# A gated delta-rule layer on one core: two accumulator banks exchanged, and the gates of a new batch in two pieces on VectorE

### Which function is being tuned?

```python
xn = _layernorm(x)                                   # x: 8 batches x 512 tokens x 256
s = attn(xn)                                         # gated delta rule, 16 heads of 64
g = silu(ffn(xn))                                    # two layers of local attention and GEGLU
out = x + s * g

# attn:
q = silu(causal_dwconv(x @ Wq, 4 taps)); k, v likewise
q, k = rope(q), rope(k), each divided by its head's norm
beta = sigmoid(x @ bw + bb)
alpha = exp(-exp(A_log) * softplus(x @ gkw + gkb + dt_bias))
per token: o = q S + D (q.k) v;  S = alpha (S - beta k (k S)) + beta k v
o = (x @ Wg) * silu(rmsnorm(o)) ;  s = o @ Wo
```

### What does the change do?

1. `CV_BANK` becomes (3, 4, 2, 3, 2, 4). Convolution 4 now goes to bank 2 and waits until VectorE is done with convolution 2 (a count of 3 where it was 2). Convolution 5 goes to bank 4, with the wait it had. The first solve of a turn (`carried`, chunk 0) waits for five accumulated convolutions of the next item where it waited for six; the transposes of the scaled keys (`keys_T`, chunk 0) wait for six where they waited for five.
2. VectorE's `gates` is cut in two. The two bias additions stay behind conv 0. The rest (`gates_mid`, L1496 to L1508) moves behind the first part of the inversion (`substitute`), ahead of conv 2.
3. `gate_sums` on TensorE and `gates_end` on VectorE move from ahead of conv 3 to behind it. On ScalarE `gates_end` moves behind the first tap of conv 3 and the silu of conv 2.

No instruction is added or taken away in a turn, but the activation tables may be loaded at other places.

```diff
-CV_BANK = (3, 4, 2, 3, 4, 2)
+CV_BANK = (3, 4, 2, 3, 2, 4)
...
             if conv:
                 first_tap(i, s, 2)
+                first_tap(i, s, 3)
+                silu(i, 2)
             if gated is not None:
                 gates_end(gated)
-            if conv:
-                first_tap(i, s, 3)
-                silu(i, 2)
...
+        def gates_mid(nb):
             dve.wait_ge(zg_rdy, 1 + 2 * nb + 2)
-
             dve.wait_ge(eb_rdy, 1 + nb + 1)
...
             if sub:
                 substitute(sub[0])
+            if gated is not None:
+                gates_mid(gated)
             if conv:
                 conv_items(i, s, range(2, 3))
             if mid:
                 merge16_end(mid[0])
+            if conv:
+                conv_items(i, s, range(3, 4))
             if gated is not None:
                 gates_end(gated)
-            if conv:
-                conv_items(i, s, range(3, 4))
...
-                pe.wait_ge(cv_acc, 1 + val(i, 6, n - 2))
+                pe.wait_ge(cv_acc, 1 + val(i, 6, 3 if n == 4 else n - 2))
...
-                pe.wait_ge(cv_acc, 1 + val(i, 6, 5))
+                pe.wait_ge(cv_acc, 1 + val(i, 6, 6))
...
-                pe.wait_ge(cv_acc, 1 + val(min(i + 2, B * NG - 1) if isinstance(i, int) else i + 2, 6, 6))
+                pe.wait_ge(cv_acc, 1 + val(min(i + 2, B * NG - 1) if isinstance(i, int) else i + 2, 6, 5))
...
+            if conv_g:
+                conv(*conv_g, 3)
             if gated is not None:
                 gate_sums(gated)
-            if conv_g:
-                conv(*conv_g, 3)
```

More of the change, by code:

```diff
@@ L1716, in _ @@
         gates(0)
+        gates_mid(0)
         gates_end(0)
```

### What does the profiler show before the change?

How to read it: one execution, slowest core, us unless ns; L and a number is a source line. 1 busy time by engine, 2 the same in 40 slices (tenths; PEclk the granted TensorE clock), 3 DMA queues, 4 the chain that set the end, 5 groups by cost and what they waited for, 6 DMA issues and landing times.

```text
span 4365.7 us, 88936 instructions
## 1 busy us (share of the span) xinstructions
PE 3951.9 (91%) x31336; PEld 2670.1 (61%) x31336; DVE 2911.1 (67%) x6250; ACT 1871.6 (43%) x3972; POOL 1581.5 (36%) x1422
## 2 busy tenths in 40 slices
PE   5999999999999999578998998989989988989987
PEld 4555555555555555256766766767767766767675
DVE  3666666665656666488786877867867768768751
ACT  2444444443444444245444444444435435445431
POOL 2111111111111111146564655645555555646542
PEclk9999999999999999789898998998988899989976
DMA  2000000000000000211111111111111111111110
GB/s 103 1 16 1 16 1 16 1 16 1 16 1 16 1 16 1 74 30 25 30 21 36 32 20 47 25 38 24 33 38 20 32 39 28 24 36 32 20 39 6
DMA packets 299140, 105.72 MB, mean 24 GB/s; under 512 B 273265, under 2 KB 286833, under 8 KB 297841
## 3 DMA queue, kind: packets, MB, share of 16 engines
q1 hardware_dynamic: 298624, 99.24, 9.7%
HBM read 73.78 MB, written 25.95 MB: 23 GB/s over the span
## 4 chain that ended last, share of the span: by engine, by line
PE 37%; DVE 11%; issue 5%; ACT 4%; POOL 1%; DMA 0%; SPq 0%; DVEq 0%; POOLq 0%; ACTq 0%
PE d_ps L1855 6%; DVE d_acc L1522 4%; PE d_ps L2034 3%; PE d_ps L2049 3%; PE d_ps L1929 3%; PE d_ps L2068 3%; PE d_ps L1891 2%; PE d_ps L1944 2%; PE d_ps L1956 2%; PE d_ps L1833 2%; PE d_ps L1982 1%; PE d_ps L1908 1%; PE d_ps L1900 1%; PE d_ps L1870 1%; ACT d_acc L1292 1%
## 5 line engine op out<-in xcount | busy, mean ns | idle before, releaser
L231 POOL TENSOR_TENSOR f_qk<-f_m 128x512 f32<-128x512 f32 x128 | 162.3, 1273 | 1391.7 <-DVE f_m L416 1391.7
L1522 DVE SCALAR_TENSOR_TENSOR d_acc<-d_ps,d_cw,d_acc 128x511 f32<-128x511 f32 (+2 forms) x576 | 428.5, 744 | 116.3 <-ACT d_acc L1292 100.5
L1855 PE MATMUL d_ps<-d_xnT,d_wqkv 128*128 128x512 f32 x768 | 404.1, 653 | 0.5 <-DVE d_acc L1522 0.5
L316 ACT ACTIVATE f_pr<-f_sm,f_nb,f_qsc 128x256 f32<-128x256 f32 (+1 forms) x512 | 289.2, 566 | 160.8 <-DVE f_nb L453 158.9
L715 PE MATMUL f_ps<-f_m,f_w 128*128 128x512 f32 (+1 forms) x768 | 338.0, 594 | 14.5 <-DVE f_m L497 14.5
L1292 ACT ACTIVATE d_acc<-d_ps,d_cw 128x512 f32<-128x512 f32 x192 | 148.4, 774 | 350.1 <-PE d_ps L1855 349.2
L1159 POOL TENSOR_TENSOR d_qk<-d_m 128x512 f32<-128x512 f32 x128 | 162.1, 1266 | 302.5 <-DVE d_m L1533 297.3
L447 DVE CUSTOM_DVE_ANT_0 f_sm<-f_ps,f_mask 128x256 f32<-128x256 f32 (+1 forms) x512 | 179.8, 387 | 135.1 <-PE f_ps L621 129.5
L1164 POOL TENSOR_TENSOR d_rn<-d_ss,d_mhalf 128x8 f32<-128x8 f32 x128 | 221.0, 1726 | 127.8 <-DVE d_ss L1543 124.3
L715 PEld LDWEIGHTS f_ps<-f_m,f_w 128*128 128x128 f32 (+1 forms) x768 | 134.1, 178 | 214.7 <-issue 210.9
L646 PE MATMUL f_ps<-f_v,f_pT 128*128 128x64 f32 x1792 | 237.1, 273 | 19.3 <-DVE f_pT L461 19.3
(11 more groups left out here) (211 smaller groups left out, 9426.3 us busy)
## 6 DMA issues: line engine op xcount, KB each, us to landing
d_wqkv<-in_dwqkv SPq DMA_DIRECT2D x33, 768.0 KB, 4.6
blocks_scratch<-d_LT SPq DMA_DIRECT2D x128, 64.0 KB, 2.0
d_T<-inverse_scratch SPq DMA_DIRECT2D x128, 64.0 KB, 2.2
f_xin<-in_x SPq DMA_DIRECT2D x9, 512.0 KB, 4.3
d_xnT<-xnT_scratch SPq DMA_DIRECT2D x9, 512.0 KB, 6.5
xnT_scratch<-f_xT SPq DMA_DIRECT2D x8, 512.0 KB, 3.5
gate_scratch<-f_gate SPq DMA_DIRECT2D x8, 512.0 KB, 2.9
d_xnG<-xnT_scratch SPq DMA_DIRECT2D x8, 512.0 KB, 5.3
```

Of the source, the lines that this page charges most:

```text
L316: nc.scalar.activation(pr[:, u % AHEAD, j, k0:], sm[:, u % AHEAD, j, k0:], ACT.Exp, bias=nb[:, u % AHEAD, j:j + 1], scale=qsc[:, 0, w, h:h ...
L1522: V.scalar_tensor_tensor(out=a[:, k:], in0=ps[:, CV_BANK[n], 0:T - k], scalar=cw[:, X, s * CT + t, TAPS - 1 - k:TAPS - k], in1=a[:, k:], o ...
L1855: last = mm(ps[:, CV_BANK[n], :], wqkv[:, X, k, t * P:(t + 1) * P], xnT[:, k, :], start=k == 0, stop=k == KC - 1)
```

### What were the times without the change?

| | |
|---|---|
| median of 3 runs | 4372.28 us (4367.95 to 4373.02) |
| the profiled execution | 4367.48 us, its span 4365.7 us |
| TensorE matmuls busy | 3951.9 us (91%) |
| VectorE busy | 2911.1 us (67%) |
| ScalarE busy | 1871.6 us (43%) |
| GpSimd busy | 1581.5 us (36%) |
| mean granted TensorE clock | 0.932 of full speed |
| idle of L1522 (DVE d_acc) behind ACT L1292 | 100.5 us |
| idle of L1292 (ACT d_acc) behind PE L1855 | 349.2 us |

### Faster or slower?

Faster: a run takes 1.0% less time than it did.

The changed kernel takes 4325.82 us (median of 4 runs, 4320.44 to 4334.41) against 4372.4 for the kernel before (4 runs on the same chip): a ratio of 0.990, 95% interval 0.9886 to 0.9915. That is 46.6 us less, where 53 was forecast. Some lines have shifted by up to three: L1858 is `conv`, L1836 `g_proj`, L1959 `merge16_end`, L2037 the solve.

The account below looks back on a forecast made before the run. TensorE is busy 91% of the span, so only its idle or low-clock stretches could be won. Gates 48.3 plus banks 5 give 53 us off 4367.5, 4314.5; the runs' median is 4.8 higher, so 4319, range 4303 to 4343.

Parts of the forecast that it names:

- The wait for `Y`, 5.96 us: Gated tail, TensorE behind `g_proj`, waiting for VectorE's product: the 5.96 us wait shrinks to 0.3 us or nothing.
- Conv 2 on VectorE and the turn: Gated tail: conv 2 on VectorE starts 7.3 us earlier; with 0.8 more, the turn falls from 78.6 to 70.5 us.
- The five moved operations: VectorE, behind `substitute` and ahead of conv 2: all five take 1.5 us with gaps; a GpSimd hold was left out.
- The low clock in the tail: Three of seven gated tails, low through `g_proj`: each gains 3.8 us to 6.8 us, middle taken, 5.3.
- the rest of the tail has its old order: Gated tail, beyond the steps priced: order unchanged, so no further term; 8.1 us saved in all.
- The rival of low stretches in the tiles: Denser TensorE draws more low stretches in the tiles, 3.9 us each; 16 more make it slower, say 4385; chance 0.03.
- The rival with the clock low in all tails (4335): Clock stays low behind `g_proj` in all seven tails: 37 us gained, nothing from the banks, 4335; chance 0.24.
- the one with all full (4312): Clock follows idleness and all seven tails keep it: 52.8 + 7.2 = 60 us gained, 4312, down to 4304; chance 0.20.
- The gates' sum, 48.3 us: Seven gated tails, gates and sums moved: four gain 8.1 us each and three 5.3, 48.3 us in all.
- The check that 70.5 us: Gated turn after the change: 70.5 us, still 2.9 above the shortest turn without gates, leaving room for the gates' work.
- The banks, 5 us: First solve stops waiting for conv 5 and starts 0.3 us sooner, behind ScalarE's copy; 0 to 7.2 us, 5 taken.
- The sums' wait, 5.6 us: Between merge and conv 3 in gated tails, VectorE's two waits, 0.76 us, go: 0.8 us in each of seven.

Follow-up runs that it names:

- after_again: The changed kernel itself, run once more beside other runs on their chip: 4322.06 us (6 runs), ratio 0.9889 to the kernel before.
- three_tables_copy_last: Changed kernel with ScalarE's conv 0 silu behind the gates' exponentials and logarithm in gated tails, and TensorE's wait for copy L1390 last: 4290.89 us, ratio 0.9845.
- filler_at_solve: `three_tables_copy_last` plus one matmul whose result nobody reads, ahead of the first solve of each turn that convolves: 4288.42 us (6 runs), ratio 0.9849.
- copy_wait_last: Changed kernel with TensorE's wait for ScalarE's copy L1390 moved behind the first solve's other waits: 4309.69 us (5 runs), ratio 0.987.

### Why was the prediction right, and where it was off?

The verdict and the range held: 4325.82 lies between 4303 and 4343, on the slow side of 4319. Step by step:

- **The wait for `Y`, 5.96 us: right.** 0.25 us remains, forecast "0.3 us or nothing".
- **Conv 2 on VectorE and the turn: right in kind and in size.** The forecast was made from a tail whose conv 1 was partly at the low clock (its `g_proj` starts 8.8 us in). Its like is the turn from 2348.74. There `g_proj` starts 8.8 us in too, and conv 2 on VectorE 17.1 us in (2365.84 - 2348.74), released by ScalarE's tap, where 17 was forecast and 24.7 had been. The turn lasts 71.0 us, 7.6 less than 78.6 where 8.1 was forecast. TensorE and VectorE there:

```profile
2357.53 1.99 PE L1836 MATMUL d_ps<-d_wg,d_xnG 128*128 128x256 f32 x8
```
```profile
2365.84 2.31 DVE L1522 SCALAR_TENSOR_TENSOR d_acc<-d_ps,d_cw,d_acc 128x511 f32<-128x511 f32 x3 [2.34 <-ACT d_acc L1292]
```

  In the tail from 2053.72, which had the full clock from its start, `g_proj` begins 7.2 us in and conv 2 on VectorE 15.7 (2069.43 - 2053.72).
- **The five moved operations: right.** They took from 2066.06 to 2067.42, 1.36 us for the 1.5 put down, and L1501, at 0.16 us in all seven tails, met no hold by GpSimd. The bias addition L1491 keeps its 1.87 us.
- **The low clock in the tail: priced about right.** Three tails in seven were taken as low through `g_proj`, each gaining 3.8 to 6.8 us; before the change such turns lasted 78.5, 81.6 and 78.5. In the changed kernel's profile there are four. Two, where the clock was back for conv 2, last 74.8 us, 3.7 less than 78.5. In the other two, of 82.0, conv 5 still starts 2.0 us sooner in the tail than in the turn from 2364.50 (38.8 for 40.7); their loss is in the tiles.
- **The step that failed: "the rest of the tail has its old order", taken to mean that the rest of the turn keeps its time.** The sum has no term for the clock in the tiles of a gated turn. By the profiles the tails gained 44.9 us, close to the 48.3 of the sum, and the tiles behind them took back 16.3. The rival of low stretches in the tiles, with a chance of 0.03, named this, at 3.9 us each; here a long one costs 43.2 - 37.8 = 5.4. Two turns of 82.0 also meet the prediction's own sign of being wrong, over 76, and the seven average 75.4, outside the 70 to 74 forecast. How many turns get such a stretch changes between executions: five of seven in `after_again`, none in `three_tables_copy_last`. That 4325.82 came out so near 4319 owes something to luck. The rival with the clock low in all tails (4335) was too dark, the one with all full (4312) too bright: both kinds occur in one execution.
- **The gates' sum, 48.3 us.** The change gained 46.6 in all, and the runs that leave out the moved middle piece gained nothing (1.0003 and 0.9997). The check that 70.5 us is 2.9 above the shortest turn without gates misread the trace: 67.6 was the shortest of rows 1, but others without gates in the loop lasted 66.5. Over the 135 runs of the first eleven kernels and of the one before them, runs of one kernel differ by 2.8 us for each 0.001 of mean granted clock (correlation -0.90). Put on a clock of 0.938 by that slope, the kernel before stands at 4356.5, 4354.3 and 4355.0 us on three chips and the changed one at 4323.1 and 4320.2: by this estimate some 34 us come at an equal mean clock, and the other 12 or so with a higher one. It is a split by correlation and not a cause shown: `filler_at_solve` raised the mean clock of another kernel and its time didn't fall.
- **The banks, 5 us: wrong, nothing.** The step was to take the 0.20 us behind the copy, where only the copy was waited for, as what every turn would have. That row is from a turn outside the hardware loop. Inside the loop the solve comes 0.39 to 0.53 us behind the copy in both kernels, whichever bank is used, and `copy_wait_last` shows what the difference was: the satisfied waits behind the copy's. The sign "the first solve waits 1.3 us and for ScalarE" wasn't met.
- **The sums' wait, 5.6 us: gone from the rows, not resolved in the time.** L1512 waited 8.7 us for ScalarE in eight times before, and once, 2.5 us in the first batch, after. But without the sums' move the time is the same within the intervals. The second half of the tail held as forecast: in the turn from 2348.74 ScalarE is ready for the copies of `merge32` 0.50 us ahead of TensorE.
- **The mean clock:** over the runs it isn't lower than before (0.938 for `after_again`, 0.9335 for the kernel before beside it). What the tiles lost, the tails had gained.

### What carries over to other kernels?

A wait in the trace may hide slow work ahead of it: before pricing its removal, look how the neighbours without it, or with a low clock ahead of it, come out, since what the wait absorbed shows once it is gone. Where the clock varies, compare turns of the same kind, and look behind the place that was changed too: here a third of what the tails gained was lost in the tiles of the profiled execution. Where a wait on several semaphores is to be shortened, read the order in which they are waited for: the one that comes last in time should stand last in the program, and an edit on one of two equally late inputs gives little or nothing by itself. If TensorE must rest for several microseconds and can't be helped, work that nobody reads, as long as the rest, is worth a run.

### What did the runs show of the hardware?

- Rest costs twice. In the kernel before, seven rests of 3.1 to 6.2 us, three of them with a low clock already ahead, were followed by merges of up to 3.40 us for 2.08 and convolutions of up to 3.78 for 1.98, and filling them gained 31 us, 0.7% of the time. The Trainium skill (TensorE: Matmul & The Clock Gate, What's actually happening) says of the ramp that its "penalty is <1% of a typical kernel span". The runs agree in size; for a kernel whose changes are worth 1% it is no small term.
- The clock also fell in busy stretches: from 2953 us on, with TensorE busy 4.00 of 4.00 us, in convolutions and 32-column merges. What starts those stretches stays open.
- Low stretches fell into the tiles behind shorter tails more often: from conv 5 on, three gated turns of seven took 43.2 us in the changed kernel and five of seven in `after_again`, while six of seven took 37.8 before. Why stays open; `three_tables_copy_last` has none.
- A higher mean clock isn't time by itself: `filler_at_solve` raised it by 0.008 and gained nothing that was measured.
- Waits already satisfied cost TensorE 0.24 to 0.38 us here: the solve comes 0.39 to 0.53 behind the copy, against 0.15 with the copy's wait last. In the loop they are four sequencer instructions 0.1 us apart. Outside it, in the first turn and the last ones, one instruction stands there and the same waits cost 0.05 (0.20 against 0.15).
